# Two sparse mixtures of experts on sorted tiles of 128 tokens: layer 0 retiled from 256, layer 3 moved from the dense form to sorted tiles

### What is the reference?

```python
def _L0_ffn_ref(x, W1, b1, W2, b2, Wr, br):
    E, D, H = (8, 128, 512)
    routing_probs = jax.nn.softmax((x @ Wr + br) / TEMPERATURE, axis=-1)
    indices = jnp.argmax(routing_probs, axis=-1)
    out = jnp.zeros_like(x)
    for i in range(num_experts):
        mask = (indices == i).astype(x.dtype)[..., None]
        xi = x * mask
        h = jax.nn.relu(xi @ W1[i] + b1[i])
        out = out + (h @ W2[i] + b2[i])
    return out

def _L3_ffn_ref(x, Wr1, br1, Wr2, br2, Ws1, bs1, Ws2, bs2, We1, be1, We2, be2):
    I, E, K = 512, 8, 2
    xf = x.reshape(-1, Cc)
    logits = jax.nn.relu(xf @ Wr1 + br1) @ Wr2 + br2
    gates = jax.nn.softmax(logits, axis=-1)
    tg, ti = jax.lax.top_k(gates, K)
    tg = jax.nn.softmax(tg / K, axis=-1)
    out = jax.nn.silu(xf @ Ws1 + bs1) @ Ws2 + bs2
    for e in range(E):
        h = jax.nn.silu(xf @ We1[e] + be1[e]) @ We2[e] + be2[e]
        w = jnp.sum(tg * (ti == e), axis=-1)
        out = out + w[:, None] * h
    return out.reshape(Bb, Tt, Cc)
```

### What was edited?

Tiles hold 128 tokens in place of 256. Layer 0 walks 39 tiles (4096/128 + 7) in place of 23, with one send a tile in place of two, and its rings for weights and token rows have six places in place of five. In layer 3 the router, the dense mixture and the store go; `sparse_top2` takes their place. It makes two slots for each token, scatters 64 times 128 rows (each with its home row and its weight behind it), computes the shared expert, the output biases and the turn of the result while the scatters run, walks 71 tiles (2 x 4096/128 + 7) in fp32, scales each result by its weight, sends it to one of two lists of rows, and at last reads both lists, adds them and writes the output. The copy of the experts' weights to DRAM for it is made during the last attention, the zeroing of its token rows during the first; its spare home rows are written by one more DMA in `plan_sparse`. The order of GpSimd's loop (the fetch of tile t, then the send of tile t - 3) is the same in both. The diff, cut to its core:

```diff
-TS = 256
+TS = 128
 SH = TS // P
...
     ids, spare = carve(B), carve(nt * SH)
+    nt3 = sparse_tiles(2)
+    spare3 = carve(nt3 * SH)
...
+            sp.wait_ge(k.sp3_zero_in, 16 * nt3)
+            sp.wait_ge(spare_ready, 2)
+            sp.dma_start(k.sp3_x_d[:, P:P + 1].rearrange("(n p) o -> p (n o)", n=nt3 * SH), spare3,
+                         allow_slow_non_contiguous=True).then_inc(k.sp3_spare_in, 16)
...
-    NW, NX = 5, 5
+    NW, NX = 6, 6
...
+def sparse_top2(nc, k, name, nt, d, out):
...
+    NW, NX, NY, NM = 5, 5, 4, 8
...
+            def fetch(t):
+                if t >= NW:
+                    pool.wait_ge(y_done, t - NW + 1)
+                pool.indirect_dma_start(wt[t % NW], None, k.sp3_w_d[:, :],
+                                        bass.IndirectOffsetOnAxis(expert_i[:, t:t + 1], 0)).then_inc(w_in[t % NW], 16)
+
+            def send(t):
+                pool.wait_ge(y_ready, t + 1)
+                for s in range(SH):
+                    pool.indirect_dma_start(k.sp3_y_d[:, :], bass.IndirectOffsetOnAxis(home[t % NM][:, s:s + 1], 0),
+                                            ys[t % NY][:, s * P:(s + 1) * P], None).then_inc(y_out[t % NY], 16)
...
+            pool.wait_ge(k.sp3_w_in, k.sp3_w_n)
+            pool.wait_ge(k.sp3_spare_in, 16)
+            pool.wait_ge(marks_ready, 4 * G)
+            pool.wait_ge(places_ready, 1)
+            for b in range(B):
+                g, i = b // TPG, b % TPG
+                if i == 0:
+                    pool.wait_ge(staged, 2 * (g + 1))
+                for m in range(2):
+                    pool.indirect_dma_start(k.sp3_x_d[:, :], bass.IndirectOffsetOnAxis(slot_i[m][:, b:b + 1], 0),
+                                            stage[m][g][:, i * R:(i + 1) * R], None).then_inc(scattered, 16)
+            for t in range(nt + 3):
+                if t < nt:
+                    fetch(t)
+                if t >= 3:
+                    send(t - 3)
+
+        @block.sync
+        def _(sp):
+            sp.dma_start(be2, d["L3_ffn_be2"]).then_inc(be2_in, 16)
+            sp.wait_ge(scattered, 16 * 2 * B)
+            for t in range(nt):
+                if t >= NX:
+                    sp.wait_ge(y_ready, t - NX + 1)
+                sp.dma_start(xs[t % NX].rearrange("p (s r) -> p s r", s=SH),
+                             k.sp3_x_d[t * TS:(t + 1) * TS, :].rearrange("(s p) d -> p s d", s=SH)).then_inc(x_in[t % NX], 16)
+            for i in range(NY):
+                sp.wait_ge(y_out[i], 16 * SH * len(range(i, nt, NY)))
+            for g in range(G):
+                for m in range(2):
+                    at = m * T + g * GT
+                    sp.dma_start(sums[m][g].rearrange("p (i d) -> p i d", i=TPG),
+                                 k.sp3_y_d[at:at + GT, :].rearrange("(i p) d -> p i d", i=TPG)).then_inc(rows_in[g], 16)
+
+        @block.tensor
+        def _(pe):
...
+            def shared_first(g):
+                for j in range(J):
+                    if g >= 1:
+                        pe.wait_ge(sh_ready, J * (g - 1) + j + 1)
+                    pe.matmul(SHB[j], ws1[:, j * P:(j + 1) * P], tokens(k.xn_t, g * GT, GT),
+                              start=True, stop=True).then_inc(sh_done, 1)
+
+            def shared_second(g):
+                if g >= 2:
+                    pe.wait_ge(res_ready, g - 1)
+                for j in range(J):
+                    pe.wait_ge(sh_ready, J * g + j + 1)
+                    ins = pe.matmul(SYB[g % 2], ws2[:, j * P:(j + 1) * P], sh[g % 2][:, j, :], start=j == 0, stop=j == J - 1)
+                ins.then_inc(sy_done, 1)
+
+            def turn(t):
+                pe.wait_ge(x_in[t % NX], 16 * (t // NX + 1))
+                if t >= 1:
+                    pe.wait_ge(x_ready, t)
+                for s in range(SH):
+                    ins = pe.transpose(X[:, s * P:(s + 1) * P], xs[t % NX][:, s * R:s * R + P], k.ident[:, :])
+                ins.then_inc(tr_done, 1)
+
+            def first(t):
+                pe.wait_ge(w_in[t % NW], 16 * (t // NW + 1))
+                pe.wait_ge(x_ready, t + 1)
+                for j in range(J):
+                    if t >= 1:
+                        pe.wait_ge(h_ready, J * (t - 1) + j + 1)
+                    pe.matmul(SHB[j][:, 0:TS], wt[t % NW][:, j * P:(j + 1) * P], xt[t % 2], start=True, stop=True).then_inc(h_done, 1)
+
+            def second(t):
+                if t >= 2:
+                    pe.wait_ge(y_ready, t - 1)
+                pe.wait_ge(h_ready, J * (t + 1))
+                for s in range(SH):
+                    for j in range(J):
+                        ins = pe.matmul(Y[t % 2][:, s * P:(s + 1) * P], ht[t % 2][:, j, s * P:(s + 1) * P],
+                                        wt[t % NW][:, (J + j) * P:(J + j + 1) * P], start=j == 0, stop=j == J - 1)
+                ins.then_inc(y_done, 1)
+
+            pe.wait_ge(k.m3_in, k.m3_n)
+            hidden(0)
...
+            pe.wait_ge(staged, 2 * G)
+            pe.wait_ge(tot_read, 1)
+            shared_first(0)
+            for g in range(G):
+                if g + 1 < G:
+                    shared_first(g + 1)
...
+            pe.wait_ge(out_copied, G)
+            turn(0)
+            for t in range(nt):
+                first(t)
+                if t + 1 < nt:
+                    turn(t + 1)
+                if t >= 1:
+                    second(t - 1)
+            second(nt - 1)
+
...
+            for t in range(nt):
+                if t >= 2:
+                    act.wait_ge(y_done, t - 1)
+                for j in range(J):
+                    act.wait_ge(h_done, J * t + j + 1)
+                    act.activation(ht[t % 2][:, j, :], SHB[j][:, 0:TS], ACT.Silu,
+                                   bias=wt[t % NW][:, 2 * J * P + j:2 * J * P + j + 1]).then_inc(h_ready, 1)
+            o_h = out.rearrange("b s d -> s b d")
+            for g in range(G):
+                act.wait_ge(summed, 2 * (g + 1))
+                act.dma_start(o_h[:, TPG * g:TPG * (g + 1), :], sums[0][g].rearrange("p (b d) -> p b d", b=TPG)).then_inc(stored, 16)
+            act.wait_ge(stored, 16 * G)
+
...
+            def take_x(t):
+                dve.wait_ge(x_in[t % NX], 16 * (t // NX + 1))
+                dve.tensor_copy(home[t % NM], xs[t % NX].rearrange("p (s r) -> p s r", s=SH)[:, :, P])
+                dve.wait_ge(tr_done, t + 1)
+                if t >= 2:
+                    dve.wait_ge(h_done, J * (t - 1))
+                dve.tensor_copy(xt[t % 2], X[:, 0:TS]).then_inc(x_ready, 1)
+
+            def give_y(t):
+                dve.wait_ge(y_done, t + 1)
+                if t >= NY:
+                    dve.wait_ge(y_out[t % NY], 16 * SH * (t // NY))
+                for s in range(SH):
+                    at = s * R + P + 1
+                    ins = dve.tensor_scalar(ys[t % NY][:, s * P:(s + 1) * P], Y[t % 2][:, s * P:(s + 1) * P],
+                                            xs[t % NX][:, at:at + 1], None, ALU.mult)
+                ins.then_inc(y_ready, 1)
+            take_x(0)
+            for t in range(nt):
+                if t + 1 < nt:
+                    take_x(t + 1)
+                if t >= 1:
+                    give_y(t - 1)
+            give_y(nt - 1)
+            for g in range(G):
+                dve.wait_ge(rows_in[g], 32)
+                for m in range(2):
+                    other = sums[1][g] if m else tokens(k.xn_t, g * GT, GT)
+                    dve.tensor_tensor(sums[0][g], sums[0][g], other, ALU.add).then_inc(summed, 1)
+                    dve.wait_ge(summed, 2 * g + m + 1)
+
+
+def load_sparse3(sp, k, d):
+
+    sp.dma_start(k.sp3_w_d[:, 0:J * P], d["L3_ffn_We1"].rearrange("e p f -> (e p) f")).then_inc(k.sp3_w_in, 16)
+    for e in range(E):
+        sp.dma_start(k.sp3_w_d[e * P:(e + 1) * P, J * P:2 * J * P].rearrange("p (j c) -> p j c", j=J),
+                     by_chunk_rows(d["L3_ffn_We2"][e])).then_inc(k.sp3_w_in, 16)
+    sp.wait_ge(k.m3_in, k.m3_n)
+    sp.dma_start(k.sp3_w_d[:, 2 * J * P:].rearrange("(e p) j -> p e j", e=E),
+                 k.b1_3[:, J:].rearrange("p (e j) -> p e j", e=E)).then_inc(k.sp3_w_in, 16)
+
+
 def load_sparse0(sp, k, d):
...
+    zero = k.wt_b[:, 0:2 * SH * ROW2].bitcast(F32)
+    for t in range(sparse_tiles(2)):
+        sp.dma_start(k.sp3_x_d[t * TS:(t + 1) * TS, :].rearrange("(s p) d -> p s d", s=SH),
+                     zero.rearrange("p (s d) -> p s d", s=SH)).then_inc(k.sp3_zero_in, 16)
...
-            attention(nc, k, "a4", Attention(64, k.w3b, k.xn_t, k.ctx_t, k.xn_t, None, 1.0, 0.125, ready=attn3_in))
+            attention(nc, k, "a4", Attention(64, k.w3b, k.xn_t, k.ctx_t, k.xn_t, None, 1.0, 0.125, ready=attn3_in),
+                      loads=lambda sp: load_sparse3(sp, k, d))
             layer_norm(nc, k, "n8", k.xn_t, k.xn_t, gain=ln3(2), bias=ln3(3))
         feed_forward(nc, k, "f3", FeedForward(
             "plain", 1, k.xn_t, lambda e: k.f3, None, k.fb1, None, ln3(6), None, k.xn_t))
```

(316 more changed lines are left out.)

8 lines of the change are left out of this document (7 added, 1 removed).

### Where does the old version spend its time?

How to read it: one execution, slowest core, us unless ns; L and a number is a source line. 1 busy time by engine, 2 the same in 40 slices (tenths; PEclk the granted TensorE clock), 3 DMA queues, 4 the chain that set the end, 5 groups by cost and what they waited for, 6 DMA issues and landing times. The chain is left out here.

```text
span 3550.0 us, 74091 instructions
## 1 busy us (share of the span) xinstructions
PE 3141.1 (88%) x25690; PEld 2483.1 (70%) x25690; DVE 2262.7 (64%) x4255; ACT 2179.9 (61%) x5916; POOL 580.1 (16%) x842
## 2 busy tenths in 40 slices
PE   7999985768857995999999899998899998799998
PEld 5888874746634563888888688886788886377776
DVE  5777772436653553877777577776566665377776
ACT  4777762134633443655555577776676777489997
POOL 2222213630110110100100122221222220011110
PEclk9999996888968996999999899999999999799999
DMA  8000002523204220000000000000000000000000
GB/s 154 15 0 0 0 0 45 175 87 100 72 6 117 60 59 22 18 9 9 18 1 0 7 0 0 0 0 0 1 0 0 0 0 1 0 18 12 12 6 24
DMA packets 125962, 93.39 MB, mean 26 GB/s; under 512 B 49336, under 2 KB 106880, under 8 KB 125792
## 3 DMA queue, kind: packets, MB, share of 16 engines
q1 hardware_dynamic: 119984, 73.88, 8.5%
q0 software_dynamic: 5808, 17.24, 1.5%
HBM read 64.02 MB, written 31.27 MB: 27 GB/s over the span
## 5 line engine op out<-in xcount | busy, mean ns | idle before, releaser
L1653 DVE TENSOR_TENSOR f_h_lo<-f_h,f_h_hi 128x512 fp32r<-128x512 f32 x576 | 409.2, 713 | 112.9 <-ACT f_h_hi L1608 110.9
L1507 PE MATMUL score<-f_x_hi,f_w_hi 128*128 (+1 forms) x832 | 351.4, 422 | 13.9 <-DVE f_x_lo L1626 13.9
L1509 PE MATMUL score<-f_x_lo,f_w_hi 128*128 (+1 forms) x832 | 326.8, 393 | 0.0
L1508 PE MATMUL score<-f_x_hi,f_w_lo 128*128 (+1 forms) x832 | 325.3, 391 | 0.0
L1598 ACT ACTIVATE f_silu<-score 128x512 f32<-128x512 f32 x256 | 153.3, 599 | 220.5 <-PE score L1509 220.4
L748 ACT ACTIVATE work_layer<-work_layer 128x128 f32<-128x128 f32 x512 | 199.1, 397 | 123.0 <-DVE work_layer L694 123.0
L748 ACT ACTIVATE work_attention<-work_attention 128x128 f32<-128x128 f32 x512 | 199.0, 396 | 123.2 <-DVE work_attention L694 123.2
L1075 DVE TENSOR_REDUCE work_layers<-score 128x4 f32<-128x512 f32 x256 | 165.0, 687 | 137.3 <-PE score L989 137.0
L1647 DVE TENSOR_TENSOR f_h<-score,f_silu 128x512 f32<-128x512 f32 x256 | 176.4, 689 | 112.5 <-PE score L1509 110.5
L748 ACT ACTIVATE work_attention<-score,work_attention 128x128 f32<-128x128 f32 x512 | 183.3, 387 | 98.3 <-DVE work_attention L694 98.3
L675 DVE COPY work_attention<-bank 128x512 f32<-128x512 f32 x128 | 88.5, 691 | 233.7 <-PE bank L597 233.7
(11 more groups left out here) (389 smaller groups left out, 7978.6 us busy)
## 6 DMA issues: line engine op xcount, KB each, us to landing
qk_rows<-work_layers SPq DMA_DIRECT2D x16, 512.0 KB, 4.6
work_layers<-qk_rows SPq DMA_DIRECT2D x128, 64.0 KB
o_rows<-work_layers SPq DMA_DIRECT2D x128, 64.0 KB
work_layers<-o_rows SPq DMA_DIRECT2D x32, 256.0 KB, 3.4
raw_experts<-in_L_ffn_We SPq DMA_DIRECT2D x16, 256.0 KB, 2.9
work_layers<-token_rows SPq DMA_DIRECT2D x23, 129.0 KB, 2.5
token_rows<-expert_rows SPq DMA_DIRECT2D x23, 128.0 KB, 5.4
work_layer<-in_x SPq DMA_DIRECT2D x8, 256.0 KB, 3.3
```

Source lines behind the costliest of these rows:

```text
L1507: pe.matmul(bank, wh[:, at:at + P], hi, start=first, stop=False)
L1508: pe.matmul(bank, wl[:, at:at + P], hi, start=False, stop=False)
L1509: return pe.matmul(bank, wh[:, at:at + P], lo, start=False, stop=last)
L1653: dve.tensor_tensor(slot(hl, j), slot(h, j % NH), slot(hh, j).bitcast(F32), ALU.subtract).then_inc(lo_ready, 1)
```

### What were the times without the change?

| | |
|---|---|
| median of 3 runs | 3554.29 us (3549.61 to 3556.1) |
| profiled execution: time, span | 3552.01 us, 3550.0 us |
| PE (TensorE) busy | 3141.1 us, 88% of the span |
| DVE busy | 2262.7 us, 64% |
| ACT busy | 2179.9 us, 61% |
| POOL (GpSimd) busy | 580.1 us, 16% |
| mean granted TensorE clock | 0.941 of full speed |
| HBM read, written | 64.02 MB, 31.27 MB |

### What did the forecast say?

TensorE was taken to bound layer 3's dense mixture (415.06 of 420 us). Layer 3 at 78 us less and layer 0 at 34 more made net -44 us: 3510 us, 8 times in 10 between 3445 and 3590.

### Faster or slower?

The kernel now needs 2.4% less time.

The changed kernel takes 3468.27 us (median of 4 runs, 3462.33 to 3470.07) against 3555.13 us before; the ratio is 0.9756 with a 95% interval of 0.9739 to 0.9773.

The account below looks back on a forecast made before the run.

Parts of the forecast that it names:

- The dense mixture and the store go, and a serial chain comes: Layer 3: TensorE's 415.06 us and a store of about 20 us go; serial work replaces them, ending at 3472, 78 us less.
- Router and slots: Layer 3, start of the chain: logits end near 3095, then about seventy small VectorE steps set the slots by about 3120.
- The 64 scatters at 1.27 us: Layer 3, after the slots: GpSimd scatters for 81 us, to about 3201, hiding the shared expert; first tile near 3210.
- The tail from the last send on: Layer 3, after the tiles: last sends, read back, additions and stores, some 28 us, from 3444 to 3472.
- A tile takes 3.3 us, as two periods must hold copy, send and landing: Both tile loops: copy 0.8, send 1.3 and landing 4.4 over two periods, 3.25 us; layer 3's 71 tiles take 234 us.
- Layer 0 loses 34 us: Layer 0's tile loop: 39 tiles at 3.3 us against 23 at 4.13, 34 us more.
- The deeper rings do not touch this: Tile loops: deeper rings leave the 3.3 us period unchanged, since each fetch waits behind the send of tile t - 3.
- The way to slower, TensorE loses its clock and a tile takes 4.2 us: Both tile loops: TensorE busy two thirds; layer 3 gains only 14, layer 0 loses 69, ending at 3609; slower overall at 0.23.

### Why was the prediction right, and which step failed?

The main cause of the outcome is the exchange in layer 3. The kernel before computed all nine experts for all tokens, 420 us with TensorE busy for 415; the changed one sorts the tokens and computes the shared expert and two of the eight for each. From the router's first product to the end it takes 374.5 us in place of 483.2. With that exchange alone the kernel took 3458.0 us in place of 3556.87, 99 us less; with layer 0's retiling alone it took 3577.18, 20 us more. Together they measured 87 less. The way and the range were forecast right; the forecast gain of 44 us was half of what came.

Step by step, each said first as the prediction had it:

- **The dense mixture and the store go, and a serial chain comes.** Right, and its fixed parts were sized well. Router and slots: 54 us forecast (3066 to 3120), 52.5 measured. The 64 scatters at 1.27 us and the start of the first tile behind them: 81 and 9 forecast, 82.8 to the last landing and 4.3 from there to the first product measured, with the shared expert hidden behind the scatters (TensorE busy for 69.69 of the 82.8 us). The tail from the last send on: 28 forecast, 26.2 measured.
- **A tile takes 3.3 us, as two periods must hold copy, send and landing.** This is the step that failed. The tiles took 2.94 us in layer 3 and 3.04 in layer 0. The forecast had the right suspect, the weights' fetch that is issued only behind a send, and pieces of nearly the right size (copy 0.8, send 1.3, landing 4.4), but it counted their overlap with TensorE wrongly. From the end of TensorE's work on one tile to its start on the third tile after it there are three periods less TensorE's own work. That is two periods only where TensorE works the whole period through; here it works 2.2 us of each. So three periods must hold all the pieces: in the chain of waits send 1.3, landing 4.3, TensorE 2.2, copy and hand over 0.65 make 8.5 us, 2.83 a tile. The forecast's own pieces with its 2.1 us for TensorE, put over three periods, would have given 8.6 us and 2.87 a tile. Before the change the sum over two periods gave 3.9 us, near the 4.13 measured, but TensorE alone took 3.9 of them there; where TensorE fills the period the two sums are the same, so that stage could not test the sum. Over 71 tiles the error is 26 us, over 39 it is 10, out of 42 in all; the rest is mostly in layer 3's three fixed parts above (54, 90 and 28 us forecast), each 1.5 to 3 us shorter.
- **Layer 0 loses 34 us.** Right in sign, too large: alone it cost 20 us. Its 39 tiles at 2.92 us take 114 us, longer than the 95 of 23 at 4.13. The size was off by the same wrong sum.
- **The deeper rings do not touch this.** Right: with layer 0's rings at five places the changed kernel took 3469.49 us beside 3468.27. The fetch waits for a send, not for a free place.
- **The way to slower, TensorE loses its clock and a tile takes 4.2 us.** It came in small part. In the changed kernel's profiled execution the granted clock was 0.82 in the first half of layer 0's loop (635 to 696 us) and 0.91 in layer 3's from 3240 to 3300; in layer 3's slow rounds the second product of a tile took 1.72 us where it takes 0.91 at full clock. Then the clock stayed at 1.00 with TensorE busy for the same three quarters of the time (45.45 of 60 us against 44.90); what ended the slow rounds is not shown. They cost about 9 us by estimate, not the 99 us between this way and the forecast. With the fetch one tile less ahead the slow rounds lasted through the loop: TensorE was busy for 200 of 310 us, the granted clock was 0.73, and its tile took 4.0 us in the slow rounds where it takes 2.2 at full clock. The Trainium skill, "TensorE: Matmul & The Clock Gate", section "HAM oscillation — how this bites in real kernels", describes a loop whose waits for DMA throttle the clock again in every round; the rows of that run agree, and those of the changed kernel do so in the first part of its loops only.

What settles the loop is the two shifts of the fetch. One tile further ahead took 40 us off (3428.21 us, 2.57 us a tile in layer 3), and the DMA engines moved 259 GB/s where they had moved 228 to 237, so the changed kernel was not bound by their rate; GpSimd's two issues of 1.27 us a tile were then the bound. One tile less ahead added 199 us (3667.72 us, a single run) with a landing of 4.1 us and the slower clock on top. So the period was the time once round the loop divided by the number of tiles in it, down to the floor of GpSimd's issues.

On the landing itself: the fetch moves 128 x 4112 bytes = 0.526 MB and landed 4.3 us (median) after its issue, 4.0 at least. The Trainium skill, "DMA: Bandwidth & Descriptors", section "Anatomy of one DMA — SWDGE (gpsimd) path", gives about 2.0 us and bytes / 436e3, which is an estimate of 3.2 us for it. The trace is about 1 us above that, and the measurement decides.

### What carries over to other kernels?

When a prefetch is issued by the same in-order engine that also drains the results, write down the whole loop: every piece from one drain to the next (issue, landing, compute, copy) and how many tiles it spans, by the order in which each engine takes its pieces; the period is their quotient, with the busiest engine's time as its floor. Smaller tiles shorten an engine's work but not the landing, so they need a fetch further ahead (here one tile gave 40 us) rather than deeper rings, which gave nothing. And a change made of two parts is to be timed by its parts: here one of them, by itself, was a loss of 20 us, inside a gain of 87.

### What did the runs show of the hardware?

- An indirect DMA took GpSimd 0.95 to 0.99 us (medians) and 0.3 us to the next, whether it moved 128 rows of 4112 bytes or 128 of 512. So the fetch of a tile costs GpSimd as much for 128 tokens as for 256, while its sends fell from two issues to one.
- TensorE's granted clock was 1.00 in a stretch of layer 3's loop where it was busy for 45.45 of 60 us, 0.91 in an earlier one of the same loop where it was busy for 44.90 of 60, and 0.73 with the fetch one tile less ahead, where it was busy for 200 of 310 us and a tile took 4.9 us. The busy share alone did not tell which.
- The weights' landing in layer 3 had a median of 4.0 us with the DMA engines at a share of 0.43, 4.3 at 0.72 to 0.74 and 5.3 at 0.86. In layer 0 of the changed kernel it was 4.9 at 0.71, so the share alone does not set it.
